# Cross-attention of a decoder layer: transposed projections for four batches, scores as keys by queries, routing in groups

### What does this kernel compute?

```python
q, k, v = x @ Wq.T + bq, ctx @ Wk.T + bk, ctx @ Wv.T + bv        # 16 heads of 32
scores = clip(q @ k.T / sqrt(32), -50, 50)
scores = clip(where(attend, scores, -10000), -50, 50)
probs = softmax(scores); probs = probs / (probs.sum(-1) + 1e-8)
delta = rs * ((probs @ v) @ Wo.T + bo)
x = x + layernorm(delta) * gamma + beta
...
scores = softmax(layernorm(x) @ gate.T)                          # 64 experts
# 3 of 8 groups by their largest score, then 6 experts, then the position
# of each (token, expert) in its expert's queue: a running count over tokens
```

### Which lines change?

`attention_phase` (with its lanes, `pipeline` and `Chain`) goes, and `cross_phase` takes its place. Nothing outside the cross-attention stage changes, apart from the order in which the weights are listed. Every loop is written out, batch by batch (`t`), and the work of one step belongs to several batches.

- K and Q are projected with the weights as the stationary operand, so that they come out transposed, for 512 tokens (four batches) per matmul. ScalarE moves them out of PSUM with bias and scale. The transposes of Q and K and the block form go.
- Scores are keys by queries: 16 matmuls of 32 rows per batch, one per head. ScalarE takes the exponential straight from PSUM with the mask as its scale and bias; VectorE then bounds the exponentials in SBUF.
- The row sums are 16 matmuls by a constant (`pick`), their reciprocals are spread over 512 columns by four matmuls (`widen`), and `probs @ v` comes out transposed, so that the transposes of the attention output go as well.
- The routing works on groups of 4, 4, 3, 3, 1 and 1 batches: `rank_experts`, `choose_experts` and `place_tokens` of a group are done in one to three later steps. `SCATTER_STEP` sets when GpSimd stores the slots of each batch. In the diff below, the first loop over `t` is VectorE's order of work, the second is TensorE's.

```diff
-            def scores(i, c, L):
...
-                pe.matmul(ps[L][:, c, :], plain[L][:, c * P:(c + 1) * P], blocks[L][:, c, :, :], start=True,
-                          stop=True).then_inc(s_sc[L], 1)
...
-                    transpose4(pe, ps[L][:, 3, :], whole[L][:], ident[:]).then_inc(s_t2[L], 1)
-                    transpose4(pe, ps[L][:, 0, :], parted[L][:], ident[:]).then_inc(s_t2[L], 1)
...
-                    dve.tensor_scalar(out, src, -CLIP / SCALE, CLIP / SCALE, ALU.max, ALU.min).then_inc(s_max[L], 1)
...
+CROSS_GROUPS = ((0, 4), (4, 8), (8, 11), (11, 14), (14, 15), (15, 16))
+SCATTER_STEP = (7, 8, 9, 10, 11, 12, 13, 14, 14, 15, 15, 16, 16, 16, 17, 18)
+DRAIN = 3
...
+def group_steps(g):
+
+    last = CROSS_GROUPS[g][1] - 1
+    return (last + 2, last + 3, last + 4) if g < 3 else (last + 2, last + 2, last + 3)
...
+            def exps(t, j):
+                act.wait_ge(s_sc, t + 1)
+                if t:
+                    act.wait_ge(s_pv, t)
+                act.activation(prT[:, j, :, :], sc[j][:].rearrange("p (c s) -> p c s", c=KC), ACT.Exp,
+                               scale=attend[:, t:t + 1], bias=not_bias[:, t:t + 1]).then_inc(s_exp, 1)
...
+            def bounded(t, j):
+                dve.wait_ge(s_exp, HPC * t + j + 1)
+                dve.tensor_scalar(prT[:, j, :, :], prT[:, j, :, :], math.exp(-CLIP), math.exp(CLIP), ALU.max,
+                                  ALU.min).then_inc(s_clip, 1)
+
+            def row_sums(t):
...
+                dve.reciprocal(rinv[:], ex[1][:, 0:P]).then_inc(s_er[1], 1)
...
+            for t in range(BATCH + DRAIN):
...
+                if 1 <= t <= BATCH:
+                    attn_out(t - 1)
+                if t < BATCH:
+                    bounded(t, 0)
+                    bounded(t, 1)
+                    bounded(t, 2)
+                for u in units[0:1]:
+                    unit_out(u)
+                if t < BATCH:
+                    bounded(t, 3)
+                for g in range(NG):
+                    if group_steps(g)[1] == t and group_steps(g)[0] < t:
+                        choose_experts(g)
+                for m in ahead:
+                    norm_stats(m)
+                for m in fresh[0:1]:
+                    x_lo(m)
...
+                if 1 <= t <= BATCH:
+                    output(t - 1)
+                if 2 <= t < BATCH + 2:
+                    route_max(t - 2)
+                if 1 <= t <= BATCH:
+                    delta(t - 1)
+                for g in range(NG):
+                    if group_steps(g)[2] == t:
+                        place_tokens(g)
+                for g in range(NG):
+                    if group_steps(g)[0] == t:
+                        rank_experts(g)
...
+                if 1 <= t <= BATCH:
+                    final_norm(t - 1)
...
+                if t < BATCH:
+                    row_sums(t)
...
+            def scores(t):
...
+                for c in range(KC):
+                    for j in range(HPC):
+                        r = slice(j * HD, (j + 1) * HD)
+                        ins = pe.matmul(sc[j][:, c * P:(c + 1) * P], kT[q % 2][r, c, toks], qT[r, c, toks],
+                                        start=True, stop=True)
+                ins.then_inc(s_sc, 1)
+
+            def sums(t):
...
+                        ins = pe.matmul(out[j * HD:(j + 1) * HD, 0:P], pick[:, c, :], prT[:, j, c, :],
+                                        start=c == 0, stop=c == KC - 1)
+                ins.then_inc(s_sum, 1)
+
+            def attend_v(t):
...
+                        ins = pe.matmul(out[j * HD:(j + 1) * HD, c * P:(c + 1) * P], v_sb[t % VR][:, h * HD:(h + 1) * HD],
+                                        prT[:, j, c, :], start=True, stop=True)
+                ins.then_inc(s_pv, 1)
+
+            def widen(t):
+                out = exchange(1, ("rb", t))
+                for c in range(KC):
+                    ins = pe.matmul(out[:, c * P:(c + 1) * P], spread[:, c, :, :].rearrange("p j d -> p (j d)"), rinv[:],
+                                    start=True, stop=True)
+                ins.then_inc(s_rb, 1)
...
+            for t in range(BATCH + DRAIN):
...
+                    scores(t)
+                if 1 <= t <= BATCH:
+                    widen(t - 1)
+                for u in units[0:1]:
+                    unit(u)
...
+                    turn_final(t - 2)
...
+                    project_out(t - 1)
+                if 2 <= t < BATCH + 2:
+                    logits(t - 2)
+                for g in range(NG):
+                    if group_steps(g)[2] == t:
+                        positions(g)
+                for u in units[2:3]:
+                    unit(u)
+                if t < BATCH:
+                    sums(t)
+                    attend_v(t)
```

More of the change, by code:

```diff
@@ L29 @@
 STAGES = 6
-PEELED = 3
 CLIP = 50.0
+PROB_EPS = 1e-8
 RES_MAX = 0.3
[L35 to L86, removed]
 def matmul3(pe, out, a, b, first, last):
@@ L692, in _, with cross_units @@
             project_out(BATCH - 1)
-def attention_phase(nc, cross, x_in, ctx_in, pieces, vecs, out_x, stage, loaded_before, route=None, const=None,
-                    ahead=None):
-    ident = const["ident"]
+CROSS_GROUPS = ((0, 4), (4, 8), (8, 11), (11, 14), (14, 15), (15, 16))
+SCATTER_STEP = (7, 8, 9, 10, 11, 12, 13, 14, 14, 15, 15, 16, 16, 16, 17, 18)
+DRAIN = 3
+def cross_units(t):
+    q, r = divmod(t, XQ)
+    n = q + 1
+    if n >= QUADS:
+        return []
+    return ([("k", n, 0), ("k", n, 1), ("k", n, 2)],
+            [("k", n, 3), ("v", XQ * n), ("v", XQ * n + 1)],
+            [("v", XQ * n + 2), ("v", XQ * n + 3), ("q", n, 0)],
+            [("q", n, 1), ("q", n, 2), ("q", n, 3)])[r]
@@ new lines, in cross_fresh, with cross_context, cross_uses @@
+def cross_fresh(t):
+    q, r = divmod(t, XQ)
+    if q + 1 >= QUADS:
+        return []
+    return [XQ * (q + 1) + s for s in ((0,), (1, 2), (3,), ())[r]]
+def cross_context(t):
+    q, r = divmod(t, XQ)
+    if q + 2 >= QUADS:
+        return []
+    return [XQ * (q + 2) + s for s in ((), (), (0, 1), (2, 3))[r]]
+def group_steps(g):
+    last = CROSS_GROUPS[g][1] - 1
+    return (last + 2, last + 3, last + 4) if g < 3 else (last + 2, last + 2, last + 3)
+def cross_uses():
+    proj = [("k", 0, i) for i in range(KC)] + [("v", t) for t in range(XQ)] + [("q", 0, i) for i in range(KC)]
+    ex = [[], [("x", m) for m in range(XQ)]]
+    for t in range(BATCH + DRAIN):
+        units = cross_units(t)
+        proj += units[0:2]
+        ex[1] += [("rb", t - 1)] if 1 <= t <= BATCH else []
+        ex[1] += [("x", m) for m in cross_fresh(t)]
+        if 2 <= t < BATCH + 2:
+            ex[0] += [("xf", t - 2)]
+        if 1 <= t <= BATCH:
+            proj += [("o", t - 1)]
+        if 2 <= t < BATCH + 2:
+            ex[1] += [("lg", t - 2)]
+        for g in range(len(CROSS_GROUPS)):
+            if group_steps(g)[2] == t:
+                ex[0] += [("last", g)]
+                ex[1] += [("pos", g)]
+        proj += units[2:3]
+        if t < BATCH:
+            ex[0] += [("pv", t)]
+            ex[1] += [("sum", t)]
+    return {u: n for n, u in enumerate(proj)}, [{u: n for n, u in enumerate(e)} for e in ex]
@@ L702, in attention_phase, with cross_phase, pb @@
+def cross_phase(nc, x_in, ctx_in, pieces, vecs, out_x, stage, loaded_before, route, ident):
     with ExitStack() as ctx:
-        tag = "c_" if cross else "s_"
         def sb(name, shape, dt=F32):
-            return ctx.enter_context(nc.sbuf_tensor(tag + name, shape, dt))
+            return ctx.enter_context(nc.sbuf_tensor("c_" + name, shape, dt))
+        def pb(name):
+            return ctx.enter_context(nc.psum_tensor("c_" + name, [P, 512], F32))
         sems = []
         def sem(name):
-            sems.append(nc.alloc_semaphore(tag + name))
+            sems.append(nc.alloc_semaphore("c_" + name))
@@ L712, in sem, with ring @@
             return sems[-1]
[L714 to L720, removed]
+        def ring(make, name, n, *a):
+            return [make(f"{name}{b}", *a) for b in range(n)]
+        proj_use, ex_use = cross_uses()
+        W = XQ * P
+        NG = len(CROSS_GROUPS)
@@ L729, in attention_phase @@
[L729 to L775, removed]
@@ L790, in attention_phase @@
[L790 to L804, removed]
@@ new lines, in cross_phase @@
+        xb = ring(sb, "xb", 2, [P, H])
+        x3 = ring(sb, "x3", 2, [P, H])
+        stats2 = sb("dstats", [P, 6])
+        mv2 = sb("dmv", [P, 2])
+        fac = sb("fac", [P, 1])
+        stats3 = sb("fstats", [P, 6])
+        mv3 = sb("fmv", [P, 2])
+        rstd3 = sb("rstd3", [P, 1])
+        fT = [sb("xfT_hi", [P, KC, P], F32R), sb("xfT_lo", [P, KC, P], F32R)]
+        onehot = stage[:, 0:3, :].rearrange("p a b -> p (a b)")
+        xf = [stage[:, 3, :], stage[:, 4, :]]
+        dlt = stage[:, 5, :]
@@ new lines, in cross_phase @@
+        chosen = sb("chosen", [P, XQ + 1, E], BF16)
+        posn = sb("posn", [P, XQ, E])
```

(289 more changed lines are left out.)

1041 lines of the change are left out of this document (433 added, 608 removed).

### What does the profiler show before the change?

The page is one execution under the profiler, slowest core; times in us unless marked ns, Lnnn a source line. Parts: engine busy times, 40 slices in busy tenths (PEclk is TensorE's granted clock), DMA queues, the critical chain, the costliest instruction groups (busy, mean ns, idle before and its releaser), DMA issues. The chain is left out here.

```text
span 1809.3 us, 30096 instructions
## 1 busy us (share of the span) xinstructions
PE 1642.2 (91%) x9681; PEld 1363.4 (75%) x9681; DVE 1303.5 (72%) x2535; ACT 917.6 (51%) x1780; POOL 660.6 (37%) x918
## 2 busy tenths in 40 slices
PE   5999986699999999519999999999999999799996
PEld 3788864477777777418888888888888888577774
DVE  5677664667888788638888888888888888455465
ACT  3566653433333333017777777777777777412110
POOL 1222221323444444343333433443444332324553
PEclk9999998798899898659999999999999999899998
DMA  5012111311111110038777777777777775424653
GB/s 180 18 42 76 36 36 40 128 47 36 47 48 37 33 47 24 24 135 319 257 260 261 261 260 260 251 264 252 245 268 250 250 259 196 152 66 144 208 185 106
DMA packets 107439, 271.82 MB, mean 150 GB/s; under 512 B 16432, under 2 KB 16560, under 8 KB 107376
## 3 DMA queue, kind: packets, MB, share of 16 engines
q1 hardware_dynamic: 86544, 218.46, 34.7%
q0 software_dynamic: 18496, 50.45, 8.8%
q10 hardware_dynamic: 2336, 2.10, 0.4%
HBM read 228.91 MB, written 42.04 MB: 150 GB/s over the span
## 5 line engine op out<-in xcount | busy, mean ns | idle before, releaser
L1701 POOL TENSOR_TENSOR e_hid<-e_h_raw,e_hid 128x192 fp32r<-128x192 f32 (+1 forms) x192 | 177.9, 926 | 410.1 <-ACT e_hid L1757 408.7
L1915 PE MATMUL e_gu<-e_xT_hi_lo,e_wg 128*128 128x384 f32 (+1 forms) x768 | 231.0, 356 | 2.1 <-issue 1.1
L1915 PE MATMUL e_gu<-e_xT_hi_lo,e_wu 128*128 128x384 f32 (+1 forms) x768 | 229.1, 354 | 0.0
L1917 PE MATMUL e_gu<-e_xT_hi_lo,e_wg 128*128 128x192 f32 (+1 forms) x768 | 193.0, 251 | 0.0
L1917 PE MATMUL e_gu<-e_xT_hi_lo,e_wu 128*128 128x192 f32 (+1 forms) x768 | 192.9, 251 | 0.0
L1828 DVE TENSOR_TENSOR e_total<-e_gu,e_low 128x384 f32<-128x384 f32 (+1 forms) x192 | 106.2, 553 | 106.5 <-ACT e_low L1752 106.5
L93 PE MATMUL e_dn<-e_wd,e_hid 128*96 128x512 f32 (+1 forms) x384 | 154.1, 401 | 0.1
L95 PE MATMUL e_dn<-e_wd,e_hid 128*96 128x512 f32 (+1 forms) x384 | 151.4, 394 | 0.0
L94 PE MATMUL e_dn<-e_wd,e_hid 128*96 128x512 f32 (+1 forms) x384 | 150.4, 392 | 0.0
L1915 PEld LDWEIGHTS e_gu<-e_xT_hi_lo,e_wg 128*128 128x128 f32 (+1 forms) x768 | 138.0, 180 | 7.4 <-DVE e_total L1828 1.3
L1917 PEld LDWEIGHTS e_gu<-e_xT_hi_lo,e_wg 128*128 128x128 f32 (+1 forms) x768 | 139.8, 182 | 1.5
(11 more groups left out here) (274 smaller groups left out, 4287.1 us busy)
## 6 DMA issues: line engine op xcount, KB each, us to landing
e_raw_g<-in_L_ffn_Wg_dram SPq DMA_DIRECT2D x64, 704.0 KB, 6.6
e_raw_u<-in_L_ffn_Wu_dram SPq DMA_DIRECT2D x64, 704.0 KB, 8.1
e_raw_d<-in_L_ffn_Wd_dram SPq DMA_DIRECT2D x64, 512.0 KB, 4.3
y_dram<-e_y SPq DMA_DIRECT2D x64, 384.0 KB, 7.9
e_raw_d<-in_L_ffn_Wd_dram SPq DMA_DIRECT2D x64, 192.0 KB, 4.8
s_x<-in_x_dram SPq DMA_DIRECT2D x16, 256.0 KB, 3.3
s_xr<-in_x_dram SPq DMA_DIRECT2D x16, 256.0 KB, 3.5
x_dram<-s_x SPq DMA_DIRECT2D x16, 256.0 KB, 2.1
```

What stands on the lines that cost most here:

```text
L1701: pool.tensor_tensor(hid[b][1][0:n, c, :], h_raw[b][0:n, c, :], hid[b][0][0:n, c, :].bitcast(F32), ALU.subtract).then_inc(s_hl, 1)
L1915: pe.matmul(bank[0:n, 0:2 * CAP], w[b][0][:, k, m:m + n], xT[:, :, k, toks], start=k == 0, stop=False)
L1917: ins = pe.matmul(bank[0:n, 0:CAP], w[b][1][:, k, m:m + n], xT[:, 0, k, toks], start=False, stop=k == KC - 1)
```

### What were the times without the change?

| | us |
|---|---|
| time, median of 3 runs (lowest to highest) | 1808.76 (1806.81 to 1812.15) |
| time of the profiled execution | 1811.08 |
| span of the profiled execution | 1809.3 |
| PE busy over the span | 1642.2 (91%) |
| DVE busy over the span | 1303.5 (72%) |
| ACT busy over the span | 917.6 (51%) |
| POOL busy over the span | 660.6 (37%) |

### Did it help?

The edit cost 1.1% of the run time.

The changed kernel takes 1828.38 us (median of 8 runs, 1824.03 to 1833.56), the kernel before 1808.77 us in the same comparison (8 runs): a ratio of 1.0111, 95% interval 1.0093 to 1.0129, or 20 us slower. The forecast was 1715 us.

A forecast was written before the change was run, and what follows sets the result against it. The prediction took TensorE, then nearly level with VectorE, to bound cross-attention: 19 us per batch instead of 25, 16 x 6 = 96 us saved, start and end unchanged in sum, giving 1715 us (1675 to 1762 us 8 times in 10).

The forecast's parts named there:

- TensorE bounds the stage, and loses 6 to 7 us of work per batch: Cross-attention: TensorE sets the pace, busy 24.25 of 25 us, and falls to some 18 us per batch.
- Narrow scores, values and row sums: TensorE in cross-attention: scores 1.2, probs by V 1.1, sums about 1.1 us per batch, from self-attention's narrow forms.
- the widening: TensorE in cross-attention: the added widening would cost an estimated 0.6 us per batch.
- VectorE at 16 to 18 us per batch: Cross-attention: VectorE loses adds, one split and small routing instructions, gains a reciprocal; from 20.03 to 16 to 18 us.
- Two nearly level engines, so 19 us per batch: Cross-attention: TensorE and VectorE end nearly level, so a batch takes 19 us instead of 25, 96 us in all.
- some steps wait for VectorE: Cross-attention: group routing comes in bursts, so some steps wait for VectorE and others for TensorE; within the 19 us.
- The start and the end as unchanged in sum: Stage's start (twelve projections before first scores) and end (GpSimd's stores): unchanged in sum, a little gained in the last four steps.
- Contention of the bounding with GpSimd, as the way to the slower side: Rival: SBUF bounding contends with GpSimd, adding 3 us to VectorE's batch; 1840 us; chance of slower by over 0.3%: 0.05.
- The rival's other half: Cross-attention: bursts stall TensorE, its clock falls towards 0.57; 27 us per batch, 1840 us; chance of slower 0.05.

### Why was the prediction wrong?

**The main cause.** The rewrite took the work from the engines, but turned each batch's step into a ring through four engines, and put two of its links behind other work in an engine's queue: the reciprocal of the row sums behind both layer norms and the routing on VectorE, and the low part of the attention output behind the indirect stores on GpSimd. So the step fell only from 25.47 to 24.12 us, with no engine full. With the reciprocal moved ahead of the routing (and TensorE's row sums ahead of the routing's positions) and the low part computed on VectorE, the same rewrite took 1787.6 us instead of 1828.4 us and was 1.4% faster than the kernel before; its step was 20.76 us. What made it end on the slower side is that the gains in the steps, 20.3 us in all, were less than the 27.1 us of a later start and the 15.4 us of a longer end. The forecast missed by 113 us: the two repairs gave back 45.6 us, the start and the end cost 42 us, and some 26 us are left, the 1.8 us by which the repaired step is above the forecast 19 us, fifteen times. In the traces that rest lies in the steps with routing on VectorE; no run took the routing out.

**TensorE bounds the stage, and loses 6 to 7 us of work per batch.** Nearly right as a sum of work: its busy time fell by 83 us in all, 5.2 us per batch. Narrow scores, values and row sums came to 1.2 us per batch each, as the self-attention stage's rows had them; the widening was put at 0.6 us and took 1.6. Between 380 and 680 us TensorE was busy 241.80 us of 300 at a mean granted clock of 0.87, which is 19.4 us of each step of 24.12 us, where the forecast had some 18.

**VectorE at 16 to 18 us per batch.** A little high: 184.05 us of the same 300, or 14.8 us per step. But the mean hides two kinds of step: 17.6 us in the seven that rank, choose or place experts, 11.3 us in the eight others.

**Two nearly level engines, so 19 us per batch.** This is the step that failed. It took the step as little more than the larger of two sums of work, and did not follow one batch through the queues. TensorE's widening (the spreading of the reciprocals) waits for the reciprocal, which waits for the norms, which wait for TensorE's output projection of the same step: TensorE waited 40.2 us for the reciprocal and 18.9 us for the low part. Repairing one alone gave 15.4 us (the reciprocal) or 23.0 us (the low part); with the first alone, the wait for the low part grew from 18.9 to 34.4 us. Together they gave 45.6 us, and a step of 20.76 us, near the forecast 19: 18.7 us without routing, 23.1 us with it. That some steps wait for VectorE was foreseen, and is right; the mean was taken as if that cost next to nothing. In the step from 481.79 to 509.61 us the output projection was done by about 506 us, and VectorE, still choosing experts until 507.9 us, reached its addition at 509.61 us:

```profile
504.84 3.06 DVE L1330 TENSOR_REDUCE c_chosen<-stage 128x64 bf16<-128x384 f32 x4
...
506.00 0.39 PE L41 MATMUL c_pj<-c_wo_hi,c_aT_hi 128*128 128x512 f32 x1
...
509.61 0.68 DVE L1245 TENSOR_TENSOR stage<-c_pj,c_bias_out 128x512 f32<-128x512 f32 x1
```

**The start and the end as unchanged in sum.** Mis-sized by 42 us. The first scores stand behind twelve projections, and these need the context of four batches. TensorE waits 22.6 us for that context, where the kernel before waited 14.6 us for its first tokens, so its projections start 4.5 us later (332.3 instead of 327.8 us). The larger part is the projections themselves: the first scores come 41.8 us after that start, at 374.1 us, and came 16.7 us after it before, at 344.5 us. These are lines of the timelines, of the kernel before:

```profile
324.75 1.12 PE L101 MATMUL c_ps<-ident,c_xn 128*128 128x128 f32 x4 [14.60 <-DVE c_xn L1177]
327.80 0.77 PE L93 MATMUL c_ps<-c_wi_hi,c_xnT_lo 128*128 128x512 f32 x1 [1.93 <-DVE c_wi_lo L1153]
...
344.45 2.05 PE L1418 MATMUL c_ps<-c_blocks,c_plain 128*128 128x512 f32 x2 [3.19 <-ACT c_plain L1097]
```

and of the one after:

```profile
332.29 0.76 PE L39 MATMUL c_pj<-c_cT_hi,c_wk_lo 128*128 128x512 f32 x1 [22.60 <-POOL c_cT_lo L953]
...
374.12 1.17 PE L1496 MATMUL c_sc<-c_qT,c_kT 32*128 32x128 f32 x32 [0.87 <-ACT c_qT L1091]
```

The last four batches then have no projections left, and should pay that back; but there the ring was held by VectorE and GpSimd (from 660 to 762 us TensorE waited 15.9 us for the reciprocal and 15.7 us for the low part), and the last four steps took 23.3, 21.1, 28.4 and 27.9 us. The start wasn't changed in any run, so its 27 us is read from the traces alone. The end is shown by a run: with five of the six stores of each batch left out, the time from the last addition to the stage's close fell from 50.1 to 35.8 us, against 34.7 us before. The stores of the last five batches stand back to back there, 30 of them at 1.26 us, or 38 us.

**Contention of the bounding with GpSimd, as the way to the slower side.** Partly right in kind, too large in size. The bounding took a mean of 667 ns with a median of 427 ns, so contention cost an estimated 64 x 0.24 = 15 us of VectorE's time, 1 us per batch where the prediction had 3. Leaving the bounding out altogether, with all of its 41.5 us of work, gained 14.8 us, and left both waits of the ring as they were. The rival's other half, bursts of routing that stall TensorE at a lower clock, to 27 us per batch, held for the clock: eight of the sixteen widenings, after waits of 2.6 to 9.9 us, took 1.9 to 2.1 us, the others 1.2 us. It held in part for the bursts: the seven steps with routing took 26.9 us on average, but the eight others 21.7 us. Spreading the routing was no cure: one batch at a time, with both repairs in place, took 10.3 us more than in groups. What the steps would take with less routing on VectorE was not run.

### What carries over to other kernels?

Before summing the work of each engine, follow one item through one step and write down for each link which engine's queue it stands in and what stands ahead of it there. A link of a ring belongs ahead of everything in its queue that only a later step needs; when one such wait is repaired, look where it went before judging the repair. A pipeline that fills with the work of four items pays for that at its start, and gets it back at its end only if the end is bounded by the work that was done ahead.

### What did the runs show of the hardware?

A bounding in SBUF, with one tensor as input, takes 0.41 to 0.43 us when GpSimd is quiet, and 0.43 us beside an indirect store of GpSimd's as well, where the clip from PSUM of the kernel before took 0.68 us for the same 128 by 512. Beside GpSimd's subtraction and addition it takes up to 3.47 us. From the timeline of the kernel after:

```profile
553.90 3.17 DVE L1226 TENSOR_SCALAR c_prT<-c_prT 128x512 f32<-128x512 f32 x1 [1.79 <-ACT c_prT L1098]
554.23 1.31 POOL L964 TENSOR_TENSOR c_aT_lo<-c_attn,c_aT_hi 128x512 fp32r<-128x512 f32 x1
555.47 1.31 POOL L958 TENSOR_TENSOR c_xb<-c_xb,c_beta 128x512 f32<-128x512 f32 x1
```

VectorE's instruction ends at 557.07 us, 0.29 us after GpSimd's second one. With the low part moved to VectorE, the mean fell from 667 to 508 ns.

The Trainium skill, page "SBUF — State Buffer", section "SBUF: two separate sides", says that VectorE, in a mode that uses two ports, and GpSimd share a pair of ports by an exclusive lock: whichever starts first has it for its whole instruction, and the other blocks. The trace agrees that VectorE's instruction waits: it takes 3.17 us and ends after two GpSimd instructions of 1.31 us. On who was first the records do not agree with it, since VectorE's instruction is recorded as starting 0.33 us ahead of GpSimd's first.

The reciprocal of 128 columns took 0.95 us, more than an addition of 512 columns (0.69 us), and an indirect store cost GpSimd 0.96 us with 0.30 us before the next, so that the 96 of the stage are, by these figures, an estimated 121 us of GpSimd's queue.
